# Moving four of the six low-part subtractions of a layer's weights from VectorE to GpSimd

## The chip, the cores and the metric

The kernel runs on one core of one Trainium2 chip. The metric is the device time of one execution in microseconds (us), lower is better. The engines are called as the profile calls them: PE (TensorE matmul), PEld (TensorE weight load), DVE (VectorE), ACT (ScalarE), POOL (GpSimd) and SP (SyncE).

## The reference, cut to what matters

The program is one adaptive-layernorm block on x of shape 8 x 256 x 128: a modulated full attention once, and then a small network of six layers, each with a windowed attention and a gated feed-forward part. The change touches the six layers only. What one of them computes, with the parts that bear on the change:

```python
def attn_layer(x, Wqkv, qs, ksc, Wo):
    qkv = x @ Wqkv                       # Wqkv[i]: 128 x 3072, another one in each layer
    q, k, v = split(qkv, 3)              # 16 heads of 64
    q, k = l2norm(q) * qs, l2norm(k) * ksc
    q = q * cos * scale + rotate_half(q) * sin * scale
    k = k * cos / scale + rotate_half(k) * sin / scale
    return local_attention(q, k, v) @ Wo # windows of 32, each sees itself and the one before
...
for i in range(DEPTH):                   # DEPTH = 6
    x = attn_layer(shift_tokens(x), Wqkv[i], q_scale[i], k_scale[i], Wo[i]) + x
    x = ffn_layer(shift_tokens(x), ln_g[i], ln_b[i], W1[i], b1[i], W2[i], b2[i]) + x
```

## The kernel before

Everything stays in SBUF; each layer's weights are loaded ahead from HBM. The product `x @ Wqkv` is made in near-fp32 precision from three passes on PE (`proj`, L1416): x and the weights are each cut into a high part in the fp32r format and a low part, the rest, and `proj` adds high x high, high x low and low x high in one PSUM bank. A layer's weights `wqkvB` (128 x 3072, in SBUF) are therefore cut once per layer in six pieces of 128 x 512: (g, n) with g the half of the heads (0, 1) and n = 0, 1, 2 for q, k and v. ACT makes the high part, `split_high` (L1382, a cast into `w_high`, L1393); another engine makes the low part, `split_low` (L1395, `w_low` = `wqkvB` - `w_high`, the subtraction on L1400). Both operands and the output of that subtraction lie in SBUF. The subtraction waits for the semaphore of its cast; the cast waits until the last batch of the layer has used the old piece.

The eight batches are worked in four pairs per layer (p = 0 to 3; c = 2p and c + 1 are the batches of a pair). The order of the instructions of each engine in one pair is written out by hand in four functions, `pair_pe` (L1805), `pair_act` (L2079), `pair_dve` (L2229) and `pair_pool` (L2374). In one pass of such a function, pair p goes through its projections while p - 1 is in its windowed attention and p - 2 in its feed-forward part, so the end of one layer runs into the start of the next one. Every engine takes its list in order, so an instruction that waits holds up all that stand behind it on its engine. The pieces of the next layer's weights are cut in the last pair of a layer (`last(p)`); there are five such boundaries, into layers 1 to 5 (for the first layer the cutting is done elsewhere, in `join_pool`).

The chain that one batch goes through, eight chunks j (0 to 3 for the first half of the heads, 4 to 7 for the second; 128 x 512 each):

- PE projects chunk j; ACT squares it (`square`), DVE sums the squares per head (`square_sum`, `ss`) and multiplies the projection with the cosine and sine tables (`rotate_cos` into `ra`, `rotate_sin` into `rb`); POOL adds the two (`rotate_add`, L1472, `ra`). Only two buffers hold `rb`, so `rotate_sin` of chunk j waits for `rotate_add` of chunk j - 2.
- When all eight sums are there, nine small steps on 128 x 64 make the inverse norms: the first five on POOL (`norm_step`, `sx` and `nt`, L1488 to L1499), four on DVE (L1501 to L1506). POOL then scales each chunk (`normalise`, L1513, `qn`), PE transposes it (`turn`, the flips of `qn`, L336) and ACT copies it out (`turn_copy`).
- PE makes the scores into banks that ACT has filled with the mask (`mask`, L1537), DVE takes off the row maximum, ACT takes the exponent, DVE sums and inverts (`row_inverse`, `rl`), POOL scales with the inverse (`soft_norm`, L1590, `sp`), PE transposes (`turn_p`, the flips of `sp`), ACT copies (`copy_p`), PE multiplies with v (`values`).

In `pair_pe`, `turn` of batch c chunk 4 waits until `rotate_sin` of batch c + 1 chunk 2 is done; `turn` of chunk 6 waits for chunk 3 of c + 1. `values` of batch c waits for `m_add` of the pair two back (DVE, L1799). `scaled_rope` (DVE, L1411) makes the rotation tables of the next layer at the end of the last pair, behind the last `rotate_sin` and ahead of DVE's norm steps. The load of the weights after next waits until all six low parts are made; the last of them, (1, 2), was made on POOL and still is, in the pair after the boundary.

Before, `split_low` of (0, 0), (0, 1), (1, 0) and (1, 1) stood in `pair_dve`, and those of (0, 2) and (1, 2) in `pair_pool`.

Of the kernel before, what the change touches and what calls it, by code (L numbers as in the profile page):

```python
# [76 lines left out]
def build(nc, x, wq, wk, wv, wo, Wqkv, q_scale, k_scale, Wo, ln_g, ln_b, W1, b1, W2, b2, c, wmod,  # L77
          eye_in, masks_in, ropeA_in, ropeB_in, out):
    with ExitStack() as ctx:
# [1315 lines left out]
        def split_low(e, l, g, n):  # L1395
            if l == DEPTH:
                return
            c_ = slice(g * CH, (g + 1) * CH)
            e.wait_ge(b_wh.sem, b_wh.at(l, g * 3 + n))
            e.tensor_tensor(w_low[:, n, c_], wqkvB[:, n, c_], w_high[:, n, c_].bitcast(F32), ALU.subtract)\  # L1400
             .then_inc((b_wv if n == 2 else b_wl).sem, 1)
# [68 lines left out]
        def rotate_add(e, l, c, j):  # L1470
            e.wait_ge(b_ab.sem, b_ab.at(l * B + c, j))
            e.tensor_tensor(ra[:, j, :], ra[:, j, :], rb[:, j % 2, :], ALU.add).then_inc(b_ad.sem, 1)  # L1472
# [330 lines left out]
        last = lambda q: q % FP == FP - 1  # L1803
# [425 lines left out]
        def pair_dve(e, l, p, on):  # L2229
            c = 2 * p  # L2230
            if on(p):
                xt_low(e, l, c)
                xt_low(e, l, c + 1)
                square_sum(e, l, c, 0)
                rotate_cos(e, l, c, 0)
                rotate_sin(e, l, c, 0)
                square_sum(e, l, c, 1)
                rotate_cos(e, l, c, 1)
                rotate_sin(e, l, c, 1)
                square_sum(e, l, c, 2)  # L2240
            if on(p - 1):
                row_max(e, l, c - 1, 0)
                less_max(e, l, c - 1, 0)
            if on(p):
                rotate_cos(e, l, c, 2)
            if on(p - 1):
                row_max(e, l, c - 1, 1)
            if on(p):
                rotate_sin(e, l, c, 2)
            if on(p - 1):  # L2250
                less_max(e, l, c - 1, 1)
            if on(p):
                square_sum(e, l, c, 3)
                rotate_cos(e, l, c, 3)
                rotate_sin(e, l, c, 3)
                square_sum(e, l, c, 4)
                rotate_cos(e, l, c, 4)
                rotate_sin(e, l, c, 4)
            if on(p - 2):
                gated(e, l, p - 2, 0)  # L2260
            if on(p - 1):
                row_sum(e, l, c - 1, 0)
            if on(p):
                square_sum(e, l, c, 5)
            if on(p - 1):
                row_inverse(e, l, c - 1, 0)
            if on(p):
                rotate_cos(e, l, c, 5)
                rotate_sin(e, l, c, 5)
            if on(p - 1):  # L2270
                row_sum(e, l, c - 1, 1)
                row_inverse(e, l, c - 1, 1)
            if on(p):
                square_sum(e, l, c, 6)
                rotate_cos(e, l, c, 6)
                rotate_sin(e, l, c, 6)
                square_sum(e, l, c, 7)
            if on(p - 1):
                row_max(e, l, c - 1, 2)
            if on(p):  # L2280
                rotate_cos(e, l, c, 7)
            if on(p - 1):
                less_max(e, l, c - 1, 2)
            if on(p):
                rotate_sin(e, l, c, 7)
                norm_step(e, l, c, 5)
                norm_step(e, l, c, 6)
                norm_step(e, l, c, 7)
                norm_step(e, l, c, 8)
            if on(p - 1):  # L2290
                row_max(e, l, c - 1, 3)
                row_sum(e, l, c - 1, 2)
                less_max(e, l, c - 1, 3)
                row_inverse(e, l, c - 1, 2)
            if on(p - 2):
                gated(e, l, p - 2, 1)
            if on(p - 1):
                out_add(e, l, c - 2)
                row_sum(e, l, c - 1, 3)
                row_inverse(e, l, c - 1, 3)  # L2300
            if on(p):
                square_sum(e, l, c + 1, 0)
                rotate_cos(e, l, c + 1, 0)
                rotate_sin(e, l, c + 1, 0)
            if on(p - 2):
                gated(e, l, p - 2, 2)
            if on(p):
                square_sum(e, l, c + 1, 1)
                rotate_cos(e, l, c + 1, 1)
                rotate_sin(e, l, c + 1, 1)  # L2310
                square_sum(e, l, c + 1, 2)
            if on(p) and last(p):
                split_low(e, l + 1, 0, 0)
            if on(p):
                rotate_cos(e, l, c + 1, 2)
            if on(p) and last(p):
                split_low(e, l + 1, 0, 1)
            if on(p):
                rotate_sin(e, l, c + 1, 2)
                square_sum(e, l, c + 1, 3)  # L2320
                rotate_cos(e, l, c + 1, 3)
                row_max(e, l, c, 0)
                less_max(e, l, c, 0)
                row_max(e, l, c, 1)
                rotate_sin(e, l, c + 1, 3)
                less_max(e, l, c, 1)
                row_sum(e, l, c, 0)
                square_sum(e, l, c + 1, 4)
                row_inverse(e, l, c, 0)
                rotate_cos(e, l, c + 1, 4)  # L2330
                row_sum(e, l, c, 1)
                rotate_sin(e, l, c + 1, 4)
                row_inverse(e, l, c, 1)
                square_sum(e, l, c + 1, 5)
                rotate_cos(e, l, c + 1, 5)
                row_max(e, l, c, 2)
                less_max(e, l, c, 2)
                row_max(e, l, c, 3)
                rotate_sin(e, l, c + 1, 5)
                less_max(e, l, c, 3)  # L2340
                row_sum(e, l, c, 2)
            if on(p - 1):
                out_add(e, l, c - 1)
            if on(p):
                row_inverse(e, l, c, 2)
                row_sum(e, l, c, 3)
                square_sum(e, l, c + 1, 6)
                row_inverse(e, l, c, 3)
            if on(p) and last(p):
                split_low(e, l + 1, 1, 0)  # L2350
            if on(p):
                rotate_cos(e, l, c + 1, 6)
                rotate_sin(e, l, c + 1, 6)
            if on(p) and last(p):
                split_low(e, l + 1, 1, 1)
            if on(p):
                square_sum(e, l, c + 1, 7)
            if on(p - 2):
                m_add(e, l, p - 2)
            if on(p):  # L2360
                rotate_cos(e, l, c + 1, 7)
                rotate_sin(e, l, c + 1, 7)
            if on(p) and last(p):
                scaled_rope(e, l + 1)
            if on(p):
                norm_step(e, l, c + 1, 5)
                norm_step(e, l, c + 1, 6)
                norm_step(e, l, c + 1, 7)
                norm_step(e, l, c + 1, 8)
            if on(p - 1):  # L2370
                l_stats(e, l, p - 1)
                l_moments(e, l, p - 1)

        def pair_pool(e, l, p, on):  # L2374
# [40 lines left out]
            if on(p):  # L2415
                normalise(e, l, c, 3)
                rotate_add(e, l, c, 7)
                normalise(e, l, c, 4)
                rotate_add(e, l, c + 1, 0)
                rotate_add(e, l, c + 1, 1)  # L2420
                normalise(e, l, c, 5)
                normalise(e, l, c, 6)
                normalise(e, l, c, 7)
                rotate_add(e, l, c + 1, 2)
                rotate_add(e, l, c + 1, 3)
            if on(p) and last(p):
                split_low(e, l + 1, 0, 2)
            if on(p):
                soft_norm(e, l, c, 0)
                soft_norm(e, l, c, 1)  # L2430
                rotate_add(e, l, c + 1, 4)
                rotate_add(e, l, c + 1, 5)
                soft_norm(e, l, c, 2)
                soft_norm(e, l, c, 3)
                norm_step(e, l, c + 1, 0)
                norm_step(e, l, c + 1, 1)
                norm_step(e, l, c + 1, 2)
                norm_step(e, l, c + 1, 3)
                norm_step(e, l, c + 1, 4)
                rotate_add(e, l, c + 1, 6)  # L2440
                normalise(e, l, c + 1, 0)
                normalise(e, l, c + 1, 1)
                normalise(e, l, c + 1, 2)
                rotate_add(e, l, c + 1, 7)
# [284 lines left out]
```

## Time and profile before

| | us |
|---|---|
| median of 3 runs | 1841.77 |
| lowest and highest | 1838.03, 1850.27 |
| the profiled execution | 1840.85 |
| its span, first to last instruction | 1839.0 |

The profile gives, for each engine, when an instruction began, how long it took, and how long its engine had stood idle before it and what ended that. A view of the span in stretches gives the busy time of each engine in each of them. A stretch of one pair is marked here by the first norm step of its first batch on POOL (L1488): it comes once in each batch, at the same place of the order. PE's matmuls are pipelined, and consecutive ones overlap in the record.

### The profile page before, as it was taken

Reading aid. Unit: us, or ns where it says so; the run is one execution under the profiler, and the core shown is the slowest. Engines: PE = TensorE matmul, PEld = TensorE weight load, DVE = VectorE, ACT = ScalarE, POOL = GpSimd, SP = SyncE. Lnnn points to the kernel's source line nnn. Section 1 sums busy time; section 2 is a strip of 40 time slices with the busy share of each in tenths; the row PEclk is TensorE's granted clock in tenths of the full one; section 3 lists DMA queues with packets and bytes.
Section 4 is the critical chain, followed back from the end, with each engine's and each line's share of the span. In section 5 each row is a group of like instructions: output and inputs, shape, how many; then the busy total and the mean of one; then the engine's idle time right before and its main releaser. Section 6 shows DMA issues by size and latency. Waiting matters only on the chain. (4 is left out here: it accounts for less than half of the span.)

```text
span 1839.0 us, 65209 instructions
## 1 busy us (share of the span) xinstructions
PE 1685.9 (92%) x26499; PEld 1384.8 (75%) x26499; DVE 1541.4 (84%) x3101; ACT 1426.3 (78%) x2822; POOL 1395.0 (76%) x1566
## 2 busy tenths in 40 slices
PE   6999976899999999899999899998999989999985
PEld 4788865778778877787787688877877877887773
DVE  5878758788989898899899788988898988888962
ACT  3676764788888888888888788888888878887872
POOL 3777767878878888878787778887787878787850
PEclk9999998999999999999999999999999999999998
DMA  5000010111021201211110212012111111120111
GB/s 165 1 1 2 1 38 21 38 32 48 22 75 50 60 23 38 75 50 40 42 39 28 69 50 59 23 38 75 50 41 42 38 29 42 40 60 28 36 34 29
DMA packets 49368, 76.85 MB, mean 42 GB/s; under 512 B 16316, under 2 KB 29768, under 8 KB 49072
## 3 DMA queue, kind: packets, MB, share of 16 engines
q1 hardware_dynamic: 47600, 70.60, 13.2%
q8 instruction: 212, 3.47, 0.8%
q10 hardware_dynamic: 1472, 2.10, 0.3%
q14 instruction: 84, 0.69, 0.1%
HBM read 21.33 MB, written 1.05 MB: 12 GB/s over the span
## 5 line engine op out<-in xcount | busy, mean ns | idle before, releaser
L1472 POOL TENSOR_TENSOR ra<-ra,rb 128x512 f32<-128x512 f32 x384 | 492.6, 1290 | 89.8 <-DVE rb L1468 89.6
L1513 POOL TENSOR_TENSOR qn<-ra,rs 128x512 f32<-128x512 f32 x384 | 399.6, 1060 | 48.2 <-DVE rs L1506 48.2
L1447 DVE TENSOR_REDUCE ss<-sq 128x8 f32<-128x512 f32 x384 | 259.4, 675 | 71.7 <-ACT sq L1436 67.9
L1590 POOL TENSOR_TENSOR sp<-sp,rl 128x512 f32<-128x512 f32 x192 | 202.1, 1053 | 108.3 <-DVE rl L1585 107.1
L1577 ACT ACTIVATE sp<-sp 128x512 f32<-128x512 f32 x192 | 121.6, 634 | 52.2 <-DVE sp L1572 51.3
L1581 DVE TENSOR_REDUCE sm<-sp 128x8 f32<-128x512 f32 x192 | 128.3, 668 | 5.4 <-ACT sp L1577 5.4
L1608 ACT COPY pt<-pS 64x512 f32<-64x512 f32 x144 | 83.3, 579 | 53.8 <-PE pS L336 52.4
L1555 PE MATMUL pQ<-kT,qT 64*32 64x64 f32 x4608 | 111.3, 226 | 11.6 <-issue 7.7
L1468 DVE TENSOR_TENSOR rb<-pQ,rope 128x512 f32<-128x512 f32 x168 | 114.4, 681 | 1.1
L1463 DVE TENSOR_TENSOR ra<-pQ,rope 128x512 f32<-128x512 f32 x168 | 113.2, 674 | 0.6 <-POOL qn L1513 0.6
L1436 ACT ACTIVATE sq<-pQ 128x512 f32<-128x512 f32 x168 | 100.3, 597 | 15.7 <-PE pQ L1428 11.6
L1555 PEld LDWEIGHTS pQ<-kT,qT 64*32 64x32 f32 x4608 | 94.5, 105 | 18.0 <-issue 16.7
L1608 ACT COPY pt<-pM 64x512 f32<-64x512 f32 x144 | 83.8, 582 | 29.5 <-PE pM L336 28.7
L488 POOL TENSOR_TENSOR ra<-ra,rb 128x512 f32<-128x512 f32 x64 | 81.6, 1291 | 30.0 <-DVE rb L484 30.0
L1644 PE MATMUL pO<-woB,early 128*128 128x128 f32 x768 | 95.7, 278 | 3.3 <-issue 2.4
L1644 PE MATMUL pO<-woB,oT 128*128 128x128 f32 x768 | 95.8, 278 | 3.1 <-issue 3.0
L1644 PEld LDWEIGHTS pO<-woB,oT 128*128 128x128 f32 x768 | 91.8, 194 | 7.8 <-issue 4.5
L1428 PE MATMUL pQ<-w_high,xsh 128*128 128x512 f32 x192 | 92.5, 482 | 2.8 <-issue 2.8
L1644 PEld LDWEIGHTS pO<-woB,early 128*128 128x128 f32 x768 | 91.2, 194 | 3.9 <-issue 2.9
L554 POOL TENSOR_TENSOR sp<-sp,rl 128x128 f32<-128x128 f32 (+1 forms) x128 | 66.8, 545 | 34.8 <-DVE rl L548 34.7
L336 PE MATMUL pS<-eye,qn 128*128 128x128 f32 x480 | 75.7, 281 | 13.1 <-POOL qn L1513 6.1
L1751 PE MATMUL pP<-early,w 128*128 128x512 f32 x144 | 77.8, 622 | 3.1 <-ACT early L1743 2.1
(340 smaller groups left out, 5889.3 us busy)
## 6 DMA issues: line engine op xcount, KB each, us to landing
vs<-v SPq DMA_DIRECT2D x96, 384.0 KB, 3.3
wqkvA<-in_L_ffn_Wqkv SPq DMA_DIRECT2D x18, 512.0 KB, 5.0
vs<-v SPq DMA_DIRECT2D x96, 64.0 KB, 3.0
fx<-xr SPq DMA_DIRECT2D x24, 224.0 KB
woB<-in_L_ffn_Wo SPq DMA_DIRECT2D x6, 512.0 KB, 4.2
w<-in_L_ffn_W SPq DMA_DIRECT2D x6, 341.0 KB, 3.0
out<-x SPq DMA_DIRECT2D x4, 256.0 KB, 2.6
x<-in_L_attn_x SPq DMA_DIRECT2D x1, 768.0 KB, 8.2
```

The source lines that it names most:

```text
L1436: e.activation(sq[:, j % 2, :], banks[PROJ_BANK[c % 2][n]], ACT.Square).then_inc(b_sq.sem, 1)
L1447: e.tensor_reduce(ss[:, j, :], sq[:, j % 2, :].rearrange("p (h d) -> p h d", d=DB), AX.X, ALU.add).then_inc(b_ss.sem, 1)
L1463: e.tensor_tensor(halves(ra[:, j, :]), r, w, ALU.mult)
L1468: e.tensor_tensor(halves(rb[:, j % 2, :]), r[:, :, ::-1, :], w, ALU.mult).then_inc(b_ab.sem, 1)
L1472: e.tensor_tensor(ra[:, j, :], ra[:, j, :], rb[:, j % 2, :], ALU.add).then_inc(b_ad.sem, 1)
L1513: e.tensor_tensor(qn[:, j % 4, :].rearrange("p (h d) -> p h d", d=DB), ra[:, j, :].rearrange("p (h d) -> p h d", d=DB), rs[:, c % 2, 8 * j ...
L1555: i = e.matmul(o[h][WIN * j:WIN * j + WIN, lo:lo + 2 * WIN], qT[g][r, k, WIN * w:WIN * w + WIN], kT[g][r, k, WIN * w:WIN * w + 2 * WIN], s ...
L1577: e.activation(sp[:, u, :], sp[:, u, :], ACT.Exp, scale=8.0).then_inc(b_ex.sem, 1)
L1581: e.tensor_reduce(sm[:, u, :], groups(sp[:, u, :]), AX.X, ALU.add).then_inc(b_sm.sem, 1)
L1590: e.tensor_tensor(y, y, rl[:, u, :].unsqueeze(2).to_broadcast([P, 8, 64]), ALU.mult).then_inc(b_pn.sem, 1)
L1608: i = e.copy(pt[r, g, u % 2, :, a, :], src[r, :, :])
L1644: i = e.matmul(o[:, t * M:(t + 1) * M], oT[c % 2][:, k, t * P:(t + 1) * P], woB[:, k, :], start=(k == 0), stop=(k == PAIRS - 1))
```

## The change

`split_low` of the pieces (0, 0), (0, 1), (1, 0) and (1, 1) is taken out of `pair_dve` and put into `pair_pool`: (0, 0) behind `normalise` of batch c chunk 4, (0, 1) two `rotate_add` later, (1, 0) between the last two `soft_norm` of batch c, and (1, 1) behind the last of them, ahead of the norm steps of batch c + 1. Nothing else is changed.

```diff
 # pair_dve
                 square_sum(e, l, c + 1, 2)
-            if on(p) and last(p):
-                split_low(e, l + 1, 0, 0)
-            if on(p):
                 rotate_cos(e, l, c + 1, 2)
-            if on(p) and last(p):
-                split_low(e, l + 1, 0, 1)
-            if on(p):
                 rotate_sin(e, l, c + 1, 2)
...
                 row_inverse(e, l, c, 3)
-            if on(p) and last(p):
-                split_low(e, l + 1, 1, 0)
-            if on(p):
                 rotate_cos(e, l, c + 1, 6)
                 rotate_sin(e, l, c + 1, 6)
-            if on(p) and last(p):
-                split_low(e, l + 1, 1, 1)
-            if on(p):
                 square_sum(e, l, c + 1, 7)
...
 # pair_pool
                 normalise(e, l, c, 4)
+            if on(p) and last(p):
+                split_low(e, l + 1, 0, 0)
+            if on(p):
                 rotate_add(e, l, c + 1, 0)
                 rotate_add(e, l, c + 1, 1)
+            if on(p) and last(p):
+                split_low(e, l + 1, 0, 1)
+            if on(p):
                 normalise(e, l, c, 5)
...
                 soft_norm(e, l, c, 2)
+            if on(p) and last(p):
+                split_low(e, l + 1, 1, 0)
+            if on(p):
                 soft_norm(e, l, c, 3)
+            if on(p) and last(p):
+                split_low(e, l + 1, 1, 1)
+            if on(p):
                 norm_step(e, l, c + 1, 0)
```

POOL at the end of layer 0, in the order before, from `normalise` of batch c chunk 4 (first row) to the first norm step of batch c + 1 (`sx`); `ra` is `rotate_add`, `qn` is `normalise`, `sp` is `soft_norm`, and `w_low` here is piece (0, 2):

```order
L1513 TENSOR_TENSOR qn<-ra,rs 128x512
L1472 TENSOR_TENSOR ra<-ra,rb 128x512 x2
L1513 TENSOR_TENSOR qn<-ra,rs 128x512 x3
L1472 TENSOR_TENSOR ra<-ra,rb 128x512 x2
L1400 TENSOR_TENSOR w_low<-wqkvA,w_high 128x512
L1590 TENSOR_TENSOR sp<-sp,rl 128x512 x2
L1472 TENSOR_TENSOR ra<-ra,rb 128x512 x2
L1590 TENSOR_TENSOR sp<-sp,rl 128x512 x2
L1488 TENSOR_SCALAR sx<-ss 128x64
```

The same place in the changed kernel, from behind that first `qn` to just ahead of `sx`:

```order
L1400 TENSOR_TENSOR w_low<-wqkvA,w_high 128x512
L1472 TENSOR_TENSOR ra<-ra,rb 128x512 x2
L1400 TENSOR_TENSOR w_low<-wqkvA,w_high 128x512
L1513 TENSOR_TENSOR qn<-ra,rs 128x512 x3
L1472 TENSOR_TENSOR ra<-ra,rb 128x512 x2
L1400 TENSOR_TENSOR w_low<-wqkvA,w_high 128x512
L1590 TENSOR_TENSOR sp<-sp,rl 128x512 x2
L1472 TENSOR_TENSOR ra<-ra,rb 128x512 x2
L1590 TENSOR_TENSOR sp<-sp,rl 128x512
L1400 TENSOR_TENSOR w_low<-wqkvA,w_high 128x512
L1590 TENSOR_TENSOR sp<-sp,rl 128x512
L1400 TENSOR_TENSOR w_low<-wqkvA,w_high 128x512
```

Between these two points POOL had one subtraction and now has five. DVE at the first of its two places (`ss` is `square_sum`, `ra` and `rb` are `rotate_cos` and `rotate_sin` of batch c + 1, chunk 2), removed and added rows marked:

```order
 L1468 TENSOR_TENSOR rb<-pQ,rope 128x512
 L1447 TENSOR_REDUCE ss<-sq 128x8
-L1400 TENSOR_TENSOR w_low<-wqkvA,w_high 128x512
-L1463 TENSOR_TENSOR ra<-pQ,rope 128x512
-L1400 TENSOR_TENSOR w_low<-wqkvA,w_high 128x512
+L1463 TENSOR_TENSOR ra<-pQ,rope 128x512
 L1468 TENSOR_TENSOR rb<-pQ,rope 128x512
 L1447 TENSOR_REDUCE ss<-sq 128x8
```

The two rotations now follow the sum directly; the second place, at chunk 6, loses its two subtractions in the same way. The orders of PE and ACT are the same in both kernels.

## Rows read from the trace of the kernel before

**Rows 1.** Stretches: us; busy (x) of PE, PEld, DVE, ACT, POOL; PEclk, DMA, GB/s.

```profile
473.73:540.45 66.72, 60.65 (x1047) 48.88 (x1046) 59.05 (x112) 54.63 (x102) 53.53 (x56) 1.00 0.20 59
540.45:600.62 60.17, 59.62 (x1047) 48.96 (x1046) 54.90 (x107) 51.24 (x96) 49.46 (x54) 1.00 0.17 46
1475.31:1543.90 68.59, 61.95 (x1056) 50.24 (x1056) 58.82 (x112) 55.23 (x103) 53.56 (x56) 1.00 0.11 33
```

**Rows 2.** PE in time order, boundary pair: start, us, instruction, [idle before <-releaser].

```profile
488.98 0.21 PE L1555 MATMUL pQ<-kT,qT 64*32 64x64 f32 x1 [0.51 <-ACT pP L1537]
...
491.43 0.66 PE L336 MATMUL pQ<-eye,qn 128*128 128x128 f32 x4 [0.33 <-DVE rb L1468]
...
500.21 0.66 PE L336 MATMUL pS<-eye,sp 128*128 128x128 f32 x4
...
508.47 0.63 PE L336 MATMUL pS<-eye,sp 128*128 128x128 f32 x4 [0.87 <-POOL sp L1590]
...
522.55 0.63 PE L336 MATMUL pP<-eye,qn 128*128 128x128 f32 x4 [0.91 <-POOL qn L1513]
```

**Rows 3.** PE in time order, the pair after the boundary: the same four flips.

```profile
556.34 0.66 PE L336 MATMUL pQ<-eye,qn 128*128 128x128 f32 x4
...
564.25 0.66 PE L336 MATMUL pS<-eye,sp 128*128 128x128 f32 x4
...
571.47 0.61 PE L336 MATMUL pS<-eye,sp 128*128 128x128 f32 x4
...
582.88 0.60 PE L336 MATMUL pP<-eye,qn 128*128 128x128 f32 x4
```

**Rows 4.** All subtractions of line 1400: count, ns min/median/max, first and last start.

```profile
L1400 DVE TENSOR_TENSOR w_low<-wqkvA,w_high x20: 637/804/1868, 487.5 to 1511.9; 128x512 fp32r<-128x512 f32 x20
L1400 POOL TENSOR_TENSOR w_low<-wqkvA,w_high x16: 1265/1284/1326, 229.8 to 1523.2; 128x512 fp32r<-128x512 f32 x16
```

**Rows 5.** DVE in time order, boundary pair.

```profile
487.47 1.85 DVE L1400 TENSOR_TENSOR w_low<-wqkvA,w_high 128x512 fp32r<-128x512 f32 x1
...
490.69 0.68 DVE L1468 TENSOR_TENSOR rb<-pQ,rope 128x512 f32<-128x512 f32 x1
...
511.75 0.69 DVE L1411 TENSOR_TENSOR rope<-ropeB,qks 128x512 f32<-128x512 f32 x1
```

**Rows 6.** POOL in time order, boundary pair.

```profile
485.25 1.05 POOL L1513 TENSOR_TENSOR qn<-ra,rs 128x512 f32<-128x512 f32 x1
...
488.71 3.96 POOL L1513 TENSOR_TENSOR qn<-ra,rs 128x512 f32<-128x512 f32 x3
...
497.64 1.05 POOL L1590 TENSOR_TENSOR sp<-sp,rl 128x512 f32<-128x512 f32 x1
...
506.94 1.38 POOL L1590 TENSOR_TENSOR sp<-sp,rl 128x512 f32<-128x512 f32 x1 [1.17 <-DVE rl L1585]
509.90 0.44 POOL L1488 TENSOR_SCALAR sx<-ss 128x64 f32<-128x64 f32 x1 [1.58 <-DVE ss L1447]
...
511.90 1.68 POOL L1472 TENSOR_TENSOR ra<-ra,rb 128x512 f32<-128x512 f32 x1
```

**Rows 7.** POOL in time order, the pair after the boundary.

```profile
552.98 2.53 POOL L1472 TENSOR_TENSOR ra<-ra,rb 128x512 f32<-128x512 f32 x2
555.47 3.04 POOL L1513 TENSOR_TENSOR qn<-ra,rs 128x512 f32<-128x512 f32 x3
...
567.04 1.28 POOL L1472 TENSOR_TENSOR ra<-ra,rb 128x512 f32<-128x512 f32 x1 [1.88 <-DVE rb L1468]
568.67 1.04 POOL L1590 TENSOR_TENSOR sp<-sp,rl 128x512 f32<-128x512 f32 x1 [0.35 <-DVE rl L1585]
...
572.02 0.43 POOL L1488 TENSOR_SCALAR sx<-ss 128x64 f32<-128x64 f32 x1 [0.71 <-DVE ss L1447]
```

**Rows 8.** ACT in time order, boundary pair: the casts of pieces (0, 0) and (1, 0).

```profile
485.10 0.62 ACT L1393 CAST w_high<-wqkvA 128x512 fp32r<-128x512 f32 x1
...
504.80 0.62 ACT L1393 CAST w_high<-wqkvA 128x512 fp32r<-128x512 f32 x1 [0.51 <-PE pP L1428]
```

## The prediction

> **What bounds the kernel now.** I read first the view of stretches, one pair of batches each. A pair inside a layer takes 60.17 us, the last pair of layer 0 66.72 [rows 1]; of the five pairs that end a layer the first and the last, 66.72 and 68.59, stand there, and the other three take 66.4 to 71.8. PE is busy 59.62 of 60.17 us in the ordinary pair, so PE sets that pace, with DVE next (54.90). In the boundary pair PE has the same 1047 matmuls and is busy 60.65 of 66.72: the 6.55 us more are waits of PE. DVE is busy 4.15 us more there, ACT 3.39, POOL 4.07.
>
> Which waits, PE's rows in time order show. I measure lateness against the pair after it: the reader takes the start of an instruction in that pair less 66.72 and compares it with its start in the boundary pair. Four flips serve as marks [rows 2, 3]: the turn of chunk 4 of batch c (556.34 - 66.72 = 489.62, begun at 491.43) is 1.81 late and waited for DVE's `rb`; the first `turn_p` (497.53; 500.21) is 2.68 late; the fourth (504.75; 508.47) 3.72 late, held 0.87 by POOL's `sp`; the turn of chunk 4 of batch c + 1 (516.16; 522.55) 6.39 late, held 0.91 by POOL's `qn`. That is nearly the whole 6.55. The earliest wait, 0.51 at 488.98, is for ACT's mask, which stands behind two casts [rows 2]; the change does not touch it.
>
> **What is removed.** Twenty subtractions on DVE, four in each of five boundaries. Alone one takes 0.64 us, the worst 1.87; on POOL each takes 1.28, with almost no spread [rows 4]. The one at 487.47 took 1.85 [rows 5], while POOL's three `qn` beside it took 3.96 instead of 3.04 [rows 6, 7]: the two engines held each other up, DVE by 1.21 and POOL by 0.92. Later, one `sp` took 1.38 instead of 1.04 [rows 6, 7] beside the subtraction of 0.64. So beside 4.1 us of DVE, POOL gets back about 1.26 us.
>
> **What is added.** Four times 1.28 us on POOL, in order, so all that stands behind waits: `ra` for DVE's next rotation, `qn` and `sp` for PE. Their casts are ready: the first ends at 485.10 + 0.62 = 485.72 [rows 8], and POOL comes to it at 486.25.
>
> **The four marks anew.**
>
> First mark. `rb` stood behind two subtractions until 490.69 [rows 5]. Now it waits for POOL's sum of chunk 0 instead: 486.25 + 1.28 + half of 2.53 [rows 4, 7] = 488.8, so it ends at 489.5. PE gets there from the scores begun at 488.98; with its 0.33 of idle taken off 491.43 [rows 2] it is at the flip at 491.10 at the latest, 1.5 late; at least 0.5 late, by the wait for the mask. DVE no longer decides.
>
> Second mark. POOL's row to the first `sp`: from 486.25 one subtraction 1.28, two `ra` 2.53, one subtraction 1.28, three `qn` 3.04, two `ra` 2.53, one subtraction 1.28, together 11.94, less 0.04 at each of six seams (552.98 + 2.53 against 555.47) [rows 7]: 497.95, against 497.64 before [rows 6]. Two more subtractions cost only 0.3 there, as the stretching goes and POOL's wait for the late `rb` is filled. `sp` ends at 499.0, PE takes it 0.1 later: 499.1, 1.6 late instead of 2.68. POOL decides this mark; it is what is late next.
>
> Third mark. The third `sp` comes 1.6 late (568.67 - 66.72 + 1.6 = 503.55) [rows 7] and ends at 504.6. The cast of (1, 0) waited for PE's projection until 504.80 [rows 8]; with PE 1.1 earlier it runs from 503.7 to 504.3, so the subtraction runs from 504.55 to 505.8. The fourth `sp` waited for `rl` until 506.94 [rows 6], behind a square that stands behind that cast; 1.1 earlier this is 505.84. Both meet, so this subtraction is covered; `sp` ends at 506.9, PE takes it 0.15 later (506.94 + 1.38 against 508.47) [rows 2, 6]: 507.0, 2.3 late instead of 3.72.
>
> Fourth mark. The fifth subtraction runs from 506.85 to 508.1 and `sx` behind it, at 508.1 instead of 509.90 [rows 6]; the ordinary place is 572.02 - 66.72 = 505.30 [rows 7], so 2.8 late instead of 4.6. From `sx` to the fourth mark it was 522.55 - 509.90 = 12.65. In this stood DVE's `rope` of 0.69, ahead of the norm steps [rows 5], and the sixth subtraction, which stays. If `rope` is now done before POOL's small steps are, the way is 11.95 and the mark 3.9 late; if it is still in the way, 12.65 and 4.6 late. DVE is ahead by its two removed subtractions (1.3) and POOL by 1.8, so it is near a tie: I take 4.2.
>
> On this the rows show a second thing: the `ra` at 511.90 took 1.68 where its like takes 1.28, beside `rope` at 511.75 [rows 5 to 7]. The Trainium skill, page SBUF — State Buffer, section Who interferes with whom, says that a VectorE instruction with two SBUF inputs contends with a GpSimd instruction that reads SBUF; `rope` is one, and the trace agrees. By that rule `rope` now falls beside POOL's small steps and holds them, which is the 4.6, and the total would be 1832.
>
> **The sum.** 6.39 - 4.2 = 2.2 us for each boundary (1.8 to 2.5 by the two ways). Five boundaries: 11 us. The profiled execution took 1840.85, which is 1839.0 of span and 1.85 around it, and lies 0.9 below the median of 1841.77: 1840.85 - 11 = 1830. With 1.4 to 3 per boundary, which leaves room for the first two marks, its own range is 1826 to 1834. The lengths of all ops are known from this trace, so the open price is only how much of POOL's 4 x 1.28 = 5.1 us is covered. Uncovered it is a loss (rival one), all covered the larger gain (rival two). I stay with the walk, which covers some 3 of the 5.
>
> **Rivals.**
>
> One, slower: POOL becomes the path from its first added subtraction to the fourth mark. Then no wait of POOL absorbs anything: the mask costs its 0.5, and six subtractions at 1.24 each, seams off, 7.4: 7.9 late instead of 6.4, 1.5 us more per boundary, 1848. For it: three of the additions stand in a stretch in which POOL has no idle time even in the ordinary pair. Against: behind them POOL waits 1.88, 0.35 and 0.71 in the ordinary pair [rows 7], and 1.17 and 1.58 in the boundary pair [rows 6]. It decides from the point where less than 1.5 us of those waits can be used.
> The Trainium skill, page GPSIMD Engine Reference, section 4.1 Engine selection, advises VectorE for elementwise work and puts GpSimd at about half the speed for two inputs; rows 4 agree, 1.28 against 0.64. By that rule the change loses as in this rival.
>
> Two, more gain: all four additions vanish in POOL's waits. Left are the mask's 0.5, two casts of 0.62 ahead of the squares of chunks 6 and 7 [rows 8] and the sixth subtraction, 1.24: 3.0 late, 3.4 gained, 1824. Against: the second mark, which POOL decides.
>
> Three, no change: ACT's six casts hold PE by almost as much, and what DVE no longer holds they do. Under 0.7 per boundary: 1838 to 1842. For it: the mask at 488.98 and the square behind the cast at 504.80 [rows 2, 8]. Against: the waits at the marks name DVE and POOL, not ACT.
>
> That the change doesn't do what it says would need POOL to stand waiting for the casts; the times above leave 0.5 us at the first and 0.25 at the fourth.
>
> **How the numbers follow.** Forecast 0.57, rival one 0.12, two 0.13, three 0.18. A measurement of this kernel can tell about 1% (18 us) from no change. Faster by more than 1% (under 1823) takes rival two and luck: half of it and 0.06 from the tail of the forecast, as the 71.8 us boundary shows that single stretches can shift by 5 us: 0.13. Slower by over 1% (above 1860) lies beyond rival one: 0.02. Within 1%: 0.85. The range takes in rivals two and three and the nearer half of rival one: 1821 to 1844.
>
> **What would show it.** In the changed profile, no subtraction on DVE, and 36 on POOL at 1.28; the three `qn` in one piece at 3.04; the boundary pairs 2.2 us shorter, at 64.3 to 64.5 where the clock is full; PE's first `turn_p` 1.6 late and waiting for POOL, no wait of PE for `rb` at the first mark; `sx` 2.8 late. Wrong I am if the first mark still waits for DVE, if `sx` stands more than 4.6 late (rival one), or if PE's waits there name ACT (rival three).

## The result and the profile after

| | before | after |
|---|---|---|
| median, us | 1842.82 (10 runs) | 1832.89 (10 runs) |
| lowest and highest | 1835.55, 1850.27 | 1831.38, 1839.73 |
| profiled execution; its span | 1840.85; 1839.0 | 1832.3; 1830.5 |

The ratio of the changed kernel to the one before is 0.9959, with a 95% interval from 0.9942 to 0.9975: 0.3 to 0.6% faster, 4.6 to 10.7 us. The forecast was 1830.0 and "within 1%".

Stretches of the changed kernel, cut at the same instruction as [rows 1]: the last pair of layer 0, the pair after it, the third boundary pair and the last one (us; busy and count of PE, PEld, DVE, ACT, POOL; PEclk, DMA share, GB/s).

```profile
474.09:538.67 64.58, 60.45 (x1047) 48.81 (x1046) 55.81 (x108) 54.28 (x102) 57.05 (x61) 1.00 0.20 61
538.67:598.81 60.14, 59.58 (x1047) 48.98 (x1046) 54.90 (x107) 51.22 (x96) 49.43 (x54) 1.00 0.17 46
...
967.10:1035.95 68.85, 61.21 (x1047) 50.08 (x1046) 55.63 (x108) 54.65 (x102) 57.37 (x60) 0.98 0.19 57
...
1467.18:1534.16 66.98, 61.77 (x1056) 50.15 (x1056) 55.76 (x108) 55.01 (x103) 57.34 (x60) 1.00 0.12 34
```

The boundary pair is 2.14 us shorter than in [rows 1] (2.15 before rounding), the ordinary pair is as it was. DVE's work in the boundary pair fell by 3.24 us and POOL's rose by 3.52. That is less than four subtractions of 1.28, mostly because POOL's own work is no longer stretched. The five boundary pairs, worked out from the starts of `sx`, were 66.7, 66.7, 71.9, 66.4 and 68.6 and are 64.6, 64.9, 68.9, 64.9 and 67.0.

PE in time order in that pair: the wait for the mask and the four marks of [rows 2].

```profile
489.33 0.21 PE L1555 MATMUL pQ<-kT,qT 64*32 64x64 f32 x1 [0.51 <-ACT pP L1537]
...
491.03 0.66 PE L336 MATMUL pQ<-eye,qn 128*128 128x128 f32 x4
...
499.46 0.63 PE L336 MATMUL pS<-eye,sp 128*128 128x128 f32 x4 [0.40 <-POOL sp L1590]
...
507.36 0.66 PE L336 MATMUL pS<-eye,sp 128*128 128x128 f32 x4 [0.55 <-ACT pt L1608]
...
520.77 0.63 PE L336 MATMUL pP<-eye,qn 128*128 128x128 f32 x4 [0.91 <-POOL qn L1513]
```

A start less the start of the pair, less the same difference in the ordinary pair of before, is the lateness of the prediction: 491.03 - 474.09 - (556.34 - 540.45) = 1.05 at the first mark (1.04 before rounding), against 1.81. The wait for `rb` is gone, that for the mask is unchanged. The table of the experiments has the other marks.

All subtractions of line 1400 in the changed kernel, which answers to [rows 4], and what POOL waited for ahead of them:

```profile
L1400 POOL TENSOR_TENSOR w_low<-wqkvA,w_high x36: 1261/1281/1303, 230.8 to 1513.5; 128x512 fp32r<-128x512 f32 x36
its engine sat idle before it (us, times) until:
  ACT w_high L1393: 3.8, 5
```

POOL in time order, with the rows that answer to [rows 6]:

```profile
486.62 1.28 POOL L1400 TENSOR_TENSOR w_low<-wqkvA,w_high 128x512 fp32r<-128x512 f32 x1
487.86 2.51 POOL L1472 TENSOR_TENSOR ra<-ra,rb 128x512 f32<-128x512 f32 x2
490.34 1.26 POOL L1400 TENSOR_TENSOR w_low<-wqkvA,w_high 128x512 fp32r<-128x512 f32 x1
491.57 3.04 POOL L1513 TENSOR_TENSOR qn<-ra,rs 128x512 f32<-128x512 f32 x3
...
498.28 2.03 POOL L1590 TENSOR_TENSOR sp<-sp,rl 128x512 f32<-128x512 f32 x2
...
504.71 1.28 POOL L1400 TENSOR_TENSOR w_low<-wqkvA,w_high 128x512 fp32r<-128x512 f32 x1 [0.16 <-ACT w_high L1393]
506.16 1.04 POOL L1590 TENSOR_TENSOR sp<-sp,rl 128x512 f32<-128x512 f32 x1 [0.17 <-DVE rl L1585]
507.16 1.27 POOL L1400 TENSOR_TENSOR w_low<-wqkvA,w_high 128x512 fp32r<-128x512 f32 x1
508.52 0.43 POOL L1488 TENSOR_SCALAR sx<-ss 128x64 f32<-128x64 f32 x1
...
510.17 0.70 POOL L1499 TENSOR_SCALAR nt<-nt 128x64 f32<-128x64 f32 x1
```

The three `qn` take 3.04 instead of 3.96. At 504.71 POOL waited 0.16 for a cast of ACT. Of the 3.8 us of such waits in the view above, 1.5 are one wait at 230.81, where the weights of layer 0 are cut; the kernel before has it too. At the five boundaries they are 2.3 us together, 1.7 of them at the fifth. The last row took 0.70. DVE's `rope` lies beside it:

```profile
509.77 0.86 DVE L1411 TENSOR_TENSOR rope<-ropeB,qks 128x512 f32<-128x512 f32 x1
510.90 1.29 DVE L1501 SCALAR_TENSOR_TENSOR nt<-nt 128x64 f32<-128x64 f32 x1 [0.27 <-POOL nt L1499]
```

And ACT ahead of the third mark: its copy of an earlier flipped `sp` ends at 506.15 + 1.16 = 507.31, behind two casts and two squares.

```profile
504.01 0.62 ACT L1393 CAST w_high<-wqkvA 128x512 fp32r<-128x512 f32 x1 [0.95 <-PE pP L1428]
...
506.15 1.16 ACT L1608 COPY pt<-pS 64x512 f32<-64x512 f32 x2
```

### The profile page after: what moved, and what is told of

Same layout as the page of the kernel before. It is cut to its first block and busy times, and to the rows that moved or that the text cites. A ratio compares the mean times of both kernels' runs of the same rounds, so it can differ in the third digit from the quotient of the medians.

```text
span 1830.5 us, 65209 instructions
## 1 busy us (share of the span) xinstructions
PE 1685.4 (92%) x26499; PEld 1385.3 (76%) x26499; DVE 1525.2 (83%) x3081; ACT 1424.0 (78%) x2822; POOL 1412.8 (77%) x1586
## 3 DMA queue, kind: packets, MB, share of 16 engines
HBM read 21.33 MB, written 1.05 MB: 12 GB/s over the span
## 5 line engine op out<-in xcount | busy, mean ns | idle before, releaser
L1513 POOL TENSOR_TENSOR qn<-ra,rs 128x512 f32<-128x512 f32 x384 | 394.8, 1047 | 48.1 <-DVE rs L1506 47.0
L1555 PE MATMUL pS<-kT,qT 64*32 64x64 f32 x3072 | 73.5, 227 | 7.9 <-issue 7.9
```

The source lines that it names most:

```text
L1513: e.tensor_tensor(qn[:, j % 4, :].rearrange("p (h d) -> p h d", d=DB), ra[:, j, :].rearrange("p (h d) -> p h d", d=DB), rs[:, c % 2, 8 * j ...
L1555: i = e.matmul(o[h][WIN * j:WIN * j + WIN, lo:lo + 2 * WIN], qT[g][r, k, WIN * w:WIN * w + WIN], kT[g][r, k, WIN * w:WIN * w + 2 * WIN], s ...
```

## The experiments

The theory after the result: the two engines no longer hold each other up, and DVE's four places are free, while POOL's four subtractions fall mostly into its waits; what stays late is due to the subtractions on POOL that no wait covers. The rivals: ACT's casts hold what is left, or POOL is full and has taken DVE's place.

Lateness in the first boundary pair, in us, for all runs (marks as in the prediction, `len` the length of the pair; one profiled execution each):

| kernel | mark 1 | mark 2 | mark 3 | sx | mark 4 | len |
|---|---|---|---|---|---|---|
| before | 1.81 | 2.68 | 3.72 | 4.61 | 6.39 | 66.7 |
| after | 1.04 | 1.56 | 2.25 | 2.85 | 4.25 | 64.6 |
| first two alone | 1.41 | 1.61 | 2.63 | 3.51 | 5.02 | 65.4 |
| last two alone | 1.83 | 2.70 | 3.43 | 4.06 | 5.67 | 66.0 |
| none of the four | 1.15 | 1.20 | 1.93 | 1.93 | 3.70 | 64.0 |
| first two on DVE, one input in PSUM | 1.13 | 1.25 | 2.28 | 3.17 | 4.97 | 65.3 |
| after, sixth later | 1.14 | 1.61 | 2.31 | 2.92 | 3.46 | 63.6 |
| after, third later | 1.14 | 1.19 | 1.92 | 2.55 | 4.17 | 64.5 |
| after, no casts | 0.92 | 1.58 | 2.04 | 2.67 | 4.28 | 64.6 |
| after, three later | 1.15 | 1.20 | 1.93 | 1.92 | 3.31 | 63.5 |
| after, load later | 1.33 | 1.57 | 2.26 | 2.87 | 4.50 | 64.8 |
| after, three later, (1, 1) in the next pair | 1.13 | 1.18 | 1.92 | 1.91 | 2.51 | 62.5 |

**Half of the change at a time.** Only (0, 0) and (0, 1) moved:

```diff
 # pair_dve of before: without
-                split_low(e, l + 1, 0, 0)
-                split_low(e, l + 1, 0, 1)
 # pair_pool of before: at the places that they have in the changed kernel
+                split_low(e, l + 1, 0, 0)
+                split_low(e, l + 1, 0, 1)
```

> Only pieces (0,0) and (0,1) go to GpSimd; (1,0) and (1,1) stay on VectorE. All numbers are of the first boundary, lateness as in the prediction; the boundary pair was 6.55 us longer than the next pair before and is 4.4 longer after the change. Theory (the gain is what VectorE's subtractions held up, place by place): first two marks as in the changed kernel, 1.1 and 1.6 late, third 2.3 to 2.6, the first norm step about 3.5 late as VectorE's square sum still stands behind two subtractions, excess of the pair about 5.4. Rival (GpSimd's queue is the path, each subtraction there costs): excess as after the change or smaller, 4.4 or less, since two subtractions fewer stand on GpSimd.

Measured 1837.3, one run; the pair 65.4. The other half, (1, 0) and (1, 1) alone:

```diff
 # pair_dve of before: without
-                split_low(e, l + 1, 1, 0)
-                split_low(e, l + 1, 1, 1)
 # pair_pool of before: at the places that they have in the changed kernel
+                split_low(e, l + 1, 1, 0)
+                split_low(e, l + 1, 1, 1)
```

> Only pieces (1,0) and (1,1) go to GpSimd; (0,0) and (0,1) stay on VectorE. Theory: first two marks as before, 1.8 and 2.7 late, third about 3.4, first norm step about 4.0, excess of the boundary pair about 5.6, so that the gains of this run and of the one with the first two add up to that of the whole change (2.1 us at this boundary). Rival (only the first two matter, since the two engines hold each other up there): excess 6.5, as before.

Measured 1842.5, one run, where the third and fifth boundary and the start vary by more than the difference; the pair is 66.0. The pairs decide here: the halves gain 1.34 and 0.72, 2.06 together, the whole change 2.15. The gains add up; neither half takes from the other. Over all five boundary pairs the halves gain 6.1 and 4.2, the whole change 10.2.

**None of the four.** An edit in `split_low`:

```diff
             e.wait_ge(b_wh.sem, b_wh.at(l, g * 3 + n))
+            if n < 2 and l > 0:
+                e.sem_inc(b_wl.sem, 1)
+                return
```

> The kernel before without the four subtractions of layers 1 to 5 on any engine (the low parts of q and k then stay those of layer 0); their semaphores are still raised. It bounds what the place of the four can give. Theory: marks 1.1, 1.2, 1.9 late, first norm step about 2.0, excess of the boundary pair about 3.5, so that the four cost about 0.9 us per boundary on GpSimd and about 3 on VectorE. Rival (ScalarE's casts hold what is left, GpSimd's four are free): excess 4.4 as after the change.

Measured 1825.5, one run; the pair 64.0, only 0.54 shorter than in the changed kernel. So the four subtractions on POOL, 5.1 us of its time, cost half a microsecond at this boundary: nearly all of them is covered. The first boundary is the kindest one: at the other four the pair without them is 0.7, 1.4, 1.3 and 1.0 shorter, so that on average they cost 0.96, the theory's 0.9. And of the 6.55 us of excess in the kernel before only 2.7 go with them (the five pairs are 3.0 shorter than before on average).

**The first two on DVE, but not against POOL.** Same count, same places as in the kernel before; one of the two inputs is a PSUM bank:

```diff
+            x_ = wqkvB[:, n, c_]
+            if g == 0 and n < 2 and l > 0:
+                x_ = banks[PROJ_BANK[1][2]]
-            e.tensor_tensor(w_low[:, n, c_], wqkvB[:, n, c_], w_high[:, n, c_].bitcast(F32), ALU.subtract)\
+            e.tensor_tensor(w_low[:, n, c_], x_, w_high[:, n, c_].bitcast(F32), ALU.subtract)\
```

> The kernel before, but the subtractions (0,0) and (0,1) on VectorE take one operand from the PSUM bank that the next rotation reads, instead of the weights in SBUF (so the low parts of these two pieces are wrong from layer 1 on): as many instructions on VectorE, at the same places, with one SBUF input instead of two. Theory (two SBUF inputs are what holds VectorE and GpSimd up against each other): the two take 0.68 us each instead of 1.85 and 0.93, the three normalisations on GpSimd 3.04 instead of 3.96, first mark 1.1 to 1.3 late instead of 1.8, excess of the boundary pair about 5.4 to 5.7. Rival (the stretch comes from GpSimd's or VectorE's load, not from the operands): 1.85 and 3.96 stay, excess 6.5.

Measured 1837.8, one run. DVE and POOL of this run at the place of [rows 5, 6]; `sx` of the pair is at 469.56:

```profile
483.30 0.68 DVE L1403 TENSOR_TENSOR w_low<-pQ,w_high 128x512 fp32r<-128x512 f32 x1
...
484.49 0.68 DVE L1403 TENSOR_TENSOR w_low<-pQ,w_high 128x512 fp32r<-128x512 f32 x1
```

```profile
484.60 3.04 POOL L1516 TENSOR_TENSOR qn<-ra,rs 128x512 f32<-128x512 f32 x3
```

0.68 instead of 1.85, and 3.04 instead of 3.96, and the pair is 1.43 shorter: as much as moving these two to POOL gains (1.34). Two subtractions on DVE cost PE nothing at the first two marks; what cost was that DVE and POOL held each other up. The Trainium skill, page SBUF — State Buffer, section Who interferes with whom, puts that on a VectorE instruction with two SBUF inputs; this run, which differs from before in that input alone, agrees.

The other half's gain of 0.72 is of another kind. At the second place the kernel before shows no stretch of DVE:

```profile
506.78 0.64 DVE L1400 TENSOR_TENSOR w_low<-wqkvA,w_high 128x512 fp32r<-128x512 f32 x1
...
508.54 0.68 DVE L1400 TENSOR_TENSOR w_low<-wqkvA,w_high 128x512 fp32r<-128x512 f32 x1
```

These 1.3 us stood ahead of the last `ss`, for which `sx` waited 1.58 [rows 6]; beside the first of them one `sp` of POOL was 0.34 longer. How the 0.72 divides between the two was not tried.

**The sixth later.** (1, 2), in the pair after the boundary, from ahead of `normalise` chunk 4 to between the first two `soft_norm`:

```diff
-            if on(p - 1) and last(p - 1):
-                split_low(e, l + (p - 1) // FP + 1, 1, 2)
-            if on(p - 1):
                 normalise(e, l, c - 1, 4)
...
                 soft_norm(e, l, c - 1, 0)
+            if on(p - 1) and last(p - 1):
+                split_low(e, l + (p - 1) // FP + 1, 1, 2)
+            if on(p - 1):
                 soft_norm(e, l, c - 1, 1)
```

> The changed kernel, and piece (1,2), the sixth, is moved on GpSimd from between the normalisations of the new layer's first pair to between two later softmax scalings, where GpSimd waited for VectorE. Theory (it costs its whole 1.24 us where it stands, as the normalisations behind it are what PE waits for): first three marks as after the change, 1.1, 1.6, 2.3 late, fourth 3.2 to 3.4 instead of 4.3, excess of the boundary pair 3.3 to 3.5 instead of 4.4. Rival (PE would wait there for something else anyway): excess 4.2 to 4.4.

Measured 1829.7, one run. The fourth mark is 3.46 late instead of 4.25, and the wait of PE ahead of it is gone: the subtraction that this change did not touch holds 0.8 of what is left. And the third boundary, where no more than the 0.9 to 1.2 of the first, second and fourth was to be had, is 4.8 shorter:

```profile
472.08:535.72 63.64, 60.11 (x1047) 48.85 (x1046) 55.37 (x108) 54.28 (x102) 57.37 (x60) 1.00 0.15 44
965.02:1029.07 64.05, 59.73 (x1047) 49.15 (x1046) 55.45 (x108) 54.54 (x102) 57.39 (x60) 1.00 0.14 40
```

**The third later.** (0, 2) from ahead of the first `sp` to behind the two:

```diff
-                split_low(e, l + 1, 0, 2)
                 soft_norm(e, l, c, 0)
                 soft_norm(e, l, c, 1)
                 rotate_add(e, l, c + 1, 4)
+                split_low(e, l + 1, 0, 2)
                 rotate_add(e, l, c + 1, 5)
```

> The changed kernel, and piece (0,2), the third, is moved on GpSimd behind two softmax scalings and a rotation sum, to where GpSimd waited for VectorE. Theory (GpSimd's queue decides the second mark): second mark 1.1 to 1.3 late instead of 1.6, third 1.9 to 2.1 instead of 2.3, first norm step 2.5 to 2.9, fourth 3.9 to 4.2, excess 4.1 to 4.3 instead of 4.4. Rival (the scores or ScalarE decide the second mark): 1.6 stays.

Measured 1835.0, one run. The second mark goes to 1.19, where the kernel without the four has it: POOL's row of work decided this mark, as the prediction said. But the gain is given back behind `sx`: the marks are 0.37, 0.33, 0.30 and then only 0.08 earlier, and the five boundary pairs together are as long as in the changed kernel (330.1). POOL in this run:

```profile
505.59 0.84 POOL L1497 TENSOR_TENSOR nt<-nt 128x64 f32<-128x64 f32 x1
506.52 0.38 POOL L1499 TENSOR_SCALAR nt<-nt 128x64 f32<-128x64 f32 x1
```

Now `rope` meets the small step ahead of the one that it met in the changed kernel, which took 0.32 there and takes 0.84 here.

**No casts.** An edit in `split_high`:

```diff
+            if l > 0:
+                e.sem_inc(b_wh.sem, 1)
+                return
             e.copy(w_high[:, n, g * CH:(g + 1) * CH], wqkvB[:, n, g * CH:(g + 1) * CH]).then_inc(b_wh.sem, 1)
```

> The changed kernel without ScalarE's casts of the high parts of layers 1 to 5 (these then stay those of layer 0, and the low parts are differences against them); the semaphores are still raised. Theory (GpSimd's queue holds most of what is left after the change): first mark about 0, second still 1.4 to 1.6, third 1.6 to 1.8, first norm step about 2.5, excess 3.9 to 4.2 instead of 4.4. Rival three of the prediction (the casts hold PE by almost as much): excess under 3.

Measured 1831.7, one run, the pair 64.6 as with the casts. The third mark is 0.2 earlier, the fourth is not: here the casts decide the third mark by that little and nothing in the end. Elsewhere they do cost something: at the second, fourth and fifth boundary the pair is 0.5, 0.5 and 1.7 shorter without them (the third is 2.0 longer, with a stop of PE of 2.0 that the changed kernel does not have). The expectation of the theory was too low as well, as `sx` is only 0.18 earlier and the way behind it is as long. Its first mark, "about 0", came out at 0.92: the wait for the mask is gone, but PE stood 0.85 in its scores without waiting for any semaphore, so what the casts cost at that mark this run does not show.

**Three later.** The two edits above, and (1, 1) moved behind `rotate_add` of chunk 6, ahead of the first `normalise` of c + 1:

```diff
-                split_low(e, l + 1, 1, 1)
                 norm_step(e, l, c + 1, 0)
...
                 rotate_add(e, l, c + 1, 6)
+                split_low(e, l + 1, 1, 1)
                 normalise(e, l, c + 1, 0)
```

> The changed kernel with (0,2) and (1,2) moved as in the two runs above, and (1,1) moved behind the norm steps and the last rotation sum, ahead of the first normalisation, where GpSimd waited 1.0 us for VectorE. Theory: marks 1.1, 1.2, 1.9, first norm step about 2.0 late, fourth about 2.6, excess about 2.7 instead of 4.4; five boundaries, so 8 to 9 us less than the changed kernel, ratio to the kernel before about 0.991. Rival (what GpSimd gives up, ScalarE's casts or VectorE's sums take): excess 4 or more, ratio 0.995 to 0.996.

Measured 1824.78 (1821.8 to 1828.77, 6 runs), ratio 0.9898 with an interval from 0.9876 to 0.9921: faster than both kernels. Up to `sx` it is where the kernel without the four is, but from there to the fourth mark 1.39 is lost, more than the expectation left there. POOL, then DVE:

```profile
509.81 1.28 POOL L1400 TENSOR_TENSOR w_low<-wqkvA,w_high 128x512 fp32r<-128x512 f32 x1
511.82 3.05 POOL L1513 TENSOR_TENSOR qn<-ra,rs 128x512 f32<-128x512 f32 x3 [0.73 <-DVE rs L1506]
```

```profile
508.86 1.07 DVE L1501 SCALAR_TENSOR_TENSOR nt<-nt 128x64 f32<-128x64 f32 x1 [0.15 <-DVE rope L1411]
509.96 1.47 DVE L1503 SCALAR_TENSOR_TENSOR nt<-nt 128x64 f32<-128x64 f32 x2
```

The two small steps of DVE at 509.96 take 0.48 in the changed kernel and 1.47 here, beside the subtraction: in a gap of POOL, but on top of the DVE steps that end this gap.

**(1, 1) in the next pair.** As the run before, but:

```diff
-                split_low(e, l + 1, 1, 1)
                 normalise(e, l, c + 1, 0)
...
                 normalise(e, l, c - 1, 7)
+            if on(p - 1) and last(p - 1):
+                split_low(e, l + (p - 1) // FP + 1, 1, 1)
+            if on(p):
                 rotate_add(e, l, c, 2)
```

> The run with all three subtractions moved, but (1, 1) not in the gap ahead of the first normalise of batch c + 1: it stands in the next pair, behind normalise of chunk 7. In the run before it, sx was 1.92 late and the fourth mark 3.31, so 1.4 was lost between them though only two casts stood there; there DVE's four norm steps and then three normalise followed the subtraction. Theory: 0.7 of the 1.4 is this subtraction, which ended after DVE's steps were done. Then the fourth mark is 2.5 to 2.8 late, the pair 62.6 to 63.0 long, and the time 1819 to 1823, as POOL waits 0.51 and 0.68 behind the new place. Rival: the way from sx to the fourth mark is set by the rope step of DVE and the late rotate_add, and the subtraction lay in a gap; then the fourth mark stays at 3.2 to 3.4 and the time within 1823 to 1827.

Measured 1821.97 (1818.0 to 1824.14, 5 runs), ratio 0.9881 with an interval from 0.9864 to 0.9898. DVE of this run:

```profile
507.64 1.07 DVE L1501 SCALAR_TENSOR_TENSOR nt<-nt 128x64 f32<-128x64 f32 x1 [0.15 <-DVE rope L1411]
508.75 0.48 DVE L1503 SCALAR_TENSOR_TENSOR nt<-nt 128x64 f32<-128x64 f32 x2
```

The small steps are back at 0.48, the fourth mark is 2.51 late as the theory had it, and the pair is 62.5 long, 0.1 under its range. It beats both kernels of this case; whether it beats the run before it the intervals leave open, though its boundary pairs are 0.7 to 1.1 shorter.

**The third boundary and the load.** In before and after the third boundary pair is 4 to 5 us longer than its neighbours. Stretches of 2 us in the changed kernel:

```profile
1014.00:1016.00 2.00, 1.96 (x78) 1.59 (x80) 1.52 (x4) 1.08 (x2) 1.83 (x3) 1.00 0.86 262
1016.00:1018.00 2.00, 0.68 (x69) 0.52 (x51) 0.50 (x1) 1.03 (x3) 1.83 (x5) 1.00 1.03 410
1018.00:1020.00 2.00, 0.04 (x6) 0.04 (x8) 0.00 (x0) 1.09 (x3) 2.00 (x2) 0.86 0.40 134
1020.00:1022.00 2.00, 2.00 (x17) 1.73 (x18) 1.48 (x3) 0.51 (x1) 1.38 (x2) 0.50 0.09 19
```

PE stands still for 3.3 us in the midst of its scores (the view of waits calls it "issue": no semaphore is waited for), while the DMA engines move 410 GB/s, the load of the weights after next; then the granted clock is 0.50, the lower of the two levels, 1.2 GHz. In the table of DMA queues, one packet of 16 KB of the queue of kind "instruction" (q8) falls into 1017 to 1018, and PE goes on at 1020. To see whether the load does it, the load alone was moved, and with it the small loads of scales that follow it in the same list:

```diff
             e.wait_ge(b_wv.sem, b_wv.at(l - 1, GROUPS - 1))
+            e.wait_ge(b_ab.sem, b_ab.at((l - 1) * B, 4))
             e.sem_inc(e_hold.sem, 1)
             load_projection(e, l)
```

> The changed kernel with one wait more: the load of the weights after next waits also for rotate_sin of chunk 4 of the new layer's first batch, so it starts some 8 to 12 us later; POOL's order and everything else stay. The question is the third boundary, which takes 68.9 us in the changed kernel and 63.6 to 64.1 in the two runs in which the sixth subtraction was moved, which also moved the load. Theory: PE runs dry there for 3.3 us because its next block of instructions, which comes in by the same DMA engines, stands behind the load at 406 GB/s, and then works at half its clock. Then the third boundary is 64.4 to 65.2, PE shows no idle time of more than 1.5 us there, and the other boundaries stay within 0.3 of the changed kernel's (64.57, 64.85, 64.86); the run takes 4 us less, 1827 to 1830. Rival: the stretch has to do with the place of the sixth subtraction on POOL or with that place in the run; then the third boundary stays at 68 to 69 and the time at 1831 to 1835.

Measured 1852.13 (1848.36 to 1856.54, 5 runs), ratio 1.0056 with an interval from 1.0036 to 1.0076: slower than both kernels, where 1827 to 1830 was expected. The third boundary did as the theory said, 65.14, with no such stop. But stops appeared elsewhere, behind three of the five loads. Waits of PE from 539 to 1310 us in this run, then the third boundary pair and the pair after it:

```profile
PE pM L336 <- issue: 7.6, 1, 7.6
PE pO L1644 <- issue: 7.4, 5, 5.2
PE pT L1624 <- issue: 5.9, 1, 5.9
```

```profile
975.70:1040.84 65.14, 59.78 (x1047) 49.04 (x1046) 55.45 (x108) 54.58 (x102) 57.36 (x60) 1.00 0.19 59
1040.84:1108.73 67.89, 60.41 (x1040) 49.41 (x1038) 55.01 (x107) 51.24 (x96) 49.52 (x54) 0.95 0.15 43
```

PE goes on at 544.04, 1048.81 and 1302.1; each time one packet of queue q8 falls into the 3 us before (541 to 543, 1046 to 1048, 1299 to 1301), and none into the 10 to 12 us before that. So the time of the load decides where PE stops, which is shown. That PE then lacks its next block of instructions was not tried by itself, but it fits more than these four places: the twelve traces have 74 stops of PE of over 1.5 us behind 290 us that no semaphore explains, and each of them ends 2.1 to 2.8 us after the start of a packet of q8. Why the packet comes late stays open. The theory had it behind the load at 406 GB/s, and in this run the large packets were through while PE stood:

```profile
540.00:542.00 2.00, 0.00 (x0) 0.00 (x0) 1.97 (x4) 0.95 (x2) 1.61 (x3) 1.00 0.11 24
...
1298.00:1300.00 2.00, 0.00 (x0) 0.00 (x0) 1.90 (x5) 0.00 (x0) 1.01 (x2) 0.50 0.10 20
```

What still moved there were packets under 512 B, those of the small loads. So at these places the DMA engines were not full when the packet was still to come. On the third boundary the theory was right, on the time it was not: putting the load elsewhere does not take the collision away, it draws another lot.

## Why the prediction came out as it did

The mechanism held in the main; three details of the walk and two sizes were off, and part of the agreement is luck.

1. *First mark.* Forecast 0.5 to 1.5 late, decided no longer by DVE; measured 1.04, and PE does not wait for `rb`. The reason was right in kind. The upper end took only the 0.33 of the wait for `rb` off the time of before; a stop of PE of 0.42 ahead of it, at 490.76 and for no semaphore, went too. The run with a PSUM input sharpens it: DVE would not have decided either if its subtractions had kept to 0.68.
2. *Second mark.* Forecast 1.6, decided by POOL; measured 1.56 with PE waiting for `sp`. With one subtraction less ahead of it, it is 1.19.
3. *Third mark.* Forecast 2.3 late; measured 2.25, but the step missed who decides. It had POOL's `sp` last. POOL was done at 506.16 + 1.04 = 507.20; ACT's copy ended at 507.31, behind its casts, and PE names it. The step left ACT's casts out of the way to this mark; without them it is 2.04. A wait of PE that names ACT was the prediction's own sign of being wrong by rival three; it stands at this one mark, and is worth 0.2 there.
4. *The cast of (1, 0).* Forecast to be ready 0.25 ahead of POOL; POOL waited for it, 0.16 here and 0.42, 0.08 and 1.05 at the second, third and fifth boundary. The cast came when the walk had it (504.63 - 0.36 = 504.27 against 504.3; this pair starts 0.36 later than before); POOL got there 0.4 earlier. At this boundary POOL's waits behind it took that up.
5. *`sx` and the fourth mark.* Forecast 2.8 and 4.2, between 3.9 with `rope` out of the way and 4.6 with `rope` in it. Measured 2.85 and 4.25. From `sx` to the mark it took 520.77 - 508.52 = 12.25, where the two ways were 11.95 and 12.65. Neither of the two came: `rope` was done at 510.63, ahead of POOL's small steps (510.87), so it did not stand in the way itself, but it held one of them up, which took 0.70 instead of 0.38, while `rope` took 0.86 instead of 0.69. That the middle of the two ways met the number is luck. The rule of the Trainium skill that the prediction weighed there, page SBUF — State Buffer, section Who interferes with whom, named the hold-up that came; its price was half of what the prediction gave it.
6. *Rival two.* The step "all four additions vanish in POOL's waits" gave it 3.4 us per boundary. Taking the four out altogether gains 2.69 at the first boundary and 3.0 on average. The step "the walk covers some 3 of the 5" was mis-sized too: of POOL's 5.1 us 4.6 are covered at the first boundary and 4.2 on average; 0.5 to 1.4 are not. The gain was small not because POOL pays much, but because most of the 6.55 never hung on these four.
7. *Rival one*, POOL as the path, fell with `sx` at 2.85; it was in place at one mark only. The advice of the Trainium skill, page GPSIMD Engine Reference, section 4.1 Engine selection, to leave elementwise work to VectorE is borne out by the price of one instruction, 1.28 against 0.64, and not by the result: on DVE these instructions took up to 1.85 and cost POOL 0.92 more. *Rival three*, ACT's casts holding almost as much as DVE did, fell with the run without them: the excess stays at 4.4, where it asked for under 3. But the casts are not free at every boundary.
8. *The sum.* Forecast 11 us from five equal boundaries, and the pairs at 64.3 to 64.5 where the clock is full. The five pairs together fell by 340.3 - 330.1 = 10.2, and not equally: 2.1, 1.9, 3.0, 1.6 and 1.6; the first, second and fourth are 64.6 and 64.9 long. From the first `sx` to that of the last pair 12.4 went. The 2.3 beyond the boundaries are not the change's: the second pair of layer 0, in which it has no edit, took 65.2 before and 61.4 after, and other pairs gave part of this back. The stretch ahead of the first `sx`, without an edit too, took 2.35 more, and the part behind 1.6 more: 8.5 of span. The first `sx` stands between 287.3 and 290.9 over the eleven kernels that change nothing ahead of it (all but the one with the late load), so 2 us up or down there say nothing on the change. The medians differ by 9.9. That the total lies so near the forecast is partly luck, as these stretches cancel each other.

## What to carry to other kernels

Before an operation is moved off a crowded engine, look at what stands beside it on the other one: a two-input operation from SBUF that took 0.64 us alone took 1.85 here and cost its neighbour 0.92, and at the first boundary taking that hold-up away was worth 1.43 of the 2.15 us gained. Where the receiving engine waits, place the moved work so that its end, and not only its start, falls into the wait, and not on the short steps of the other engine that will end it. And when a change moves the last reader of a buffer, it moves the load behind that reader too: compare the stretches one by one before putting the difference down to the compute.

## What was not expected of the hardware

- The load of 1.5 MB and PE's instruction packets: a stop of PE of 3.3 us at 406 to 410 GB/s in before and after, of 5.2 to 7.6 us when the load was put later, none over 2 us at the third boundary where the sixth subtraction was moved. Of the 10.5 us of span between the changed kernel and the one with three subtractions moved, 5.0 come from the third boundary (68.85 against 63.83), where the first, second and fourth gained 1.1 to 1.3: some 3.8 are the stop, and so luck of where the load fell.
- Small steps suffer from the hold-up too: two DVE steps on 128x64 went from 0.48 to 1.47 us beside one POOL subtraction, and POOL's steps from 0.32 to 0.84 and from 0.38 to 0.70 beside `rope`.
- An input in PSUM took the hold-up away altogether on both sides: 0.68 us on DVE with a spread under 0.01 over ten, and 3.04 for POOL's three.
